# Spline layers of a graph network: states copied over partitions by 0/1 matmuls and multiplied by broadcast factors, in place of two turns

## What was changed

In the setup, the third factor is turned to rows of edges and stored in memory (`b2flat`, four values of 25,600). In each block, four matmuls with 0/1 matrices (`pick`) copy the 32 partitions of one group of `hs` over all 128 partitions, straight into `ptt`; SyncE loads the factors of the block into `b2`, each value broadcast over 32 partitions (4 loads a block, 256 KB written); VectorE multiplies the two from PSUM into `TT`. The row transpose, the spread and ScalarE's copy are gone. TensorE's list had the row transpose before the fourth product and the four transposes after it; now all four copies stand after it.

```diff
+        f2 = g["HDW"][0:HR, 0:4].rearrange("p b w c -> p (b w c)").rearrange("p (k h c) -> p k h c", k=KS, h=2)
...
+            for k2 in range(KS):
+                e.wait_ge(s["f2c"], k2 + 1)
+                e.dma_start(g["b2flat"][k2].rearrange("(h r c) -> r h c", h=2, c=P), f2[:, k2]).then_inc(s["f2s"], 16)
...
+                e.wait_ge(s["bk"], k2 + 1)
+                after(e, s["f2c"], k2 - 1)
+                for h in range(2):
+                    mm = e.transpose((pd, pd2)[k2 % 2][0:HR, h, :], g["basis"][:, 2, h * HR:(h + 1) * HR, k2], ident)
+                mm.then_inc(s["f2t"], 1)
...
+                e.wait_ge(s["f2t"], k2 + 1)
+                e.tensor_copy(f2[:, k2], (pd, pd2)[k2 % 2][0:HR, 0:2, :]).then_inc(s["f2c"], 1)
...
         Wk, Wl = sb(c, "Wk", [P, 16, F]), sb(c, "Wl", [P, F, 16])
         gx = sb(c, "gx", [P, 2, Q, F])
         v, lk, hs = sb(c, "v", [P, P]), sb(c, "lk", [P, P]), sb(c, "hs", [P, P])
-        T4, cf = sb(c, "T4", [P, Q, KS, F]), sb(c, "cf", [P, 2, Q, KS, KS])
+        b2, pick = sb(c, "b2", [P, 2, Q, P]), sb(c, "pick", [P, Q, P])
+        cf = sb(c, "cf", [P, 2, Q, KS, KS])
         TT, prod, msg = sb(c, "TT", [P, 2, Q, P]), sb(c, "prod", [P, 2, F, 16]), sb(c, "msg", [P, Q, F])
         yz, zv = sb(c, "yz", [P, 2, NB]), sb(c, "zv", [P, 2, NB])
         A, C = V[f"a{l - 1}"], V[f"c{l - 1}"]
...
             def store(i, k, j):
                 after(e, s["zy"], i + 1)
                 e.dma_start(g["yf"][bass.ds(i + l * BLOCKS, 1)].rearrange("b p c -> (b p) c"), zv[:, k]).then_inc(s[f"yo{k}"], 16)
-            staged(e, (0, load), (1, store))
+
+            def factors(i, k, j):
+                after(e, s["ttc"], i - 1)
+                for k2 in range(KS):
+                    e.dma_start(b2[32 * k2:32 * k2 + 32, k], g["b2flat"][k2].rearrange("(q b p) -> b q p", q=Q, p=P)[i].partition_broadcast(32)).then_inc(s[f"b2{k}"], 16)
+            staged(e, (0, factors), (0, load), (1, store))
             for k in range(2):
                 e.wait_ge(s[f"yo{k}"], 16 * (BLOCKS // 2))
 
         @block.tensor
         def _(e):
             e.wait_ge(s["wp"], 1)
+            e.wait_ge(s["pk"], 1 + Q)
 
             def dense(i, k, j):
                 after(e, s["zh"], i + 1)
...
                 e.matmul(px[:, :], BD[f"R{l - 1}"], at(HS, i), start=True, stop=False)
                 e.matmul(px[:, :], gx[:, k, :, :], ident, start=False, stop=True).then_inc(s["ex"], 1)
 
-            def rows(i, k, j):
+            def copies(i, k, j):
                 after(e, s["hs"], i + 1)
-                after(e, s["t4"], i)
-                e.transpose(pt[:, :], hs[:, :], ident).then_inc(s["t1"], 1)
-
-            def columns(i, k, j):
-                after(e, s["t4"], i + 1)
                 after(e, s["ttc"], i)
                 for q in range(Q):
-                    mm = e.transpose(ptt[:, q, :], T4[:, q].rearrange("p k f -> p (k f)"), ident)
+                    mm = e.matmul(ptt[:, q, :], pick[:, q, :], hs[:, :], start=True, stop=True)
                 mm.then_inc(s["tt"], 1)
 
             def product(q):
...
                 after(e, s["mw"], i)
                 e.transpose(pm[:, :], msg[:, :, :], ident).then_inc(s["m"], 1)
             tile = [(1, product(q)) for q in range(Q)]
-            staged(e, tile[0], (2, messages), *([(0, sources)] if l > 1 else []), tile[1], tile[2], (0, rows), tile[3], (0, columns),
+            staged(e, tile[0], (2, messages), *([(0, sources)] if l > 1 else []), tile[1], tile[2], tile[3], (0, copies),
                    (0, dense))
 
         @block.scalar
...
 
             def states(i, k, j):
                 after(e, s["ey"], i + 1)
-                after(e, s["t1"], i)
+                after(e, s["tt"], i)
                 after(e, s["hsd"], i)
                 e.activation(hs[:, :], lk[:, :], ACT.Identity, bias=C, scale=A).then_inc(s["hs"], 1)
-
-            def columns(i, k, j):
-                after(e, s["tt"], i + 1)
-                after(e, s["y"], Q * (i - 1))
-                e.copy(TT[:, k], ptt[:, :, :]).then_inc(s["ttc"], 1)
 
             def dense(i, k, j):
                 after(e, s["zr"], i + 1)
                 after(e, s["st"], i - 1)
                 after(e, s[f"yo{k}"], 16 * (j - 1))
                 e.activation(zv[:, k], pz[:, :], ACT.Identity, bias=V[f"b{l}"]).then_inc(s["zv"], 1)
-            staged(e, *([(1, layer), (1, states)] if l > 1 else []), (1, columns), (0, norm), (1, dense))
+            staged(e, *([(1, layer), (1, states)] if l > 1 else []), (0, norm), (1, dense))
 
         @block.vector
         def _(e):
+            e.memset(pick[:, :, :], 0.0).then_inc(s["pk"], 1)
+            e.wait_ge(s["pk"], 1)
+            for q in range(Q):
+                e.tensor_copy(pick[32 * q:32 * q + 32, q, :], g["groups"][32 * q:32 * q + 32, :]).then_inc(s["pk"], 1)
+
             def layer(i, k, j):
 
                 after(e, s["ev"], i + 1)
...
                     after(e, s["hs"], i + 1)
                     copy(e, at(HS, i), hs[:, :]).then_inc(s["hsd"], 1)
                 else:
-                    after(e, s["t1"], i)
+                    after(e, s["tt"], i)
                     copy(e, hs[:, :], at(HS, i)).then_inc(s["hs"], 1)
 
             def factors(i, k, j):
...
                 e.tensor_tensor(cf[:, k], bc(b1, KS), bc_mid(b0, KS), ALU.mult).then_inc(s["cf"], 1)
 
             def spread(i, k, j):
-                b2 = basis[:, 2].rearrange("p (q b) k -> p q b k", q=Q)[:, :, bass.ds(i, 1)].rearrange("p q b k -> p (q b) k")
-                after(e, s["t1"], i + 1)
-                after(e, s["tt"], i)
-                e.tensor_tensor(T4[:, :, :, :], bc_mid(pt[:, :].rearrange("p (q f) -> p q f", q=Q), KS), bc(b2, F), ALU.mult).then_inc(s["t4"], 1)
+                after(e, s[f"b2{k}"], 64 * j)
+                after(e, s["tt"], i + 1)
+                after(e, s["y"], Q * (i - 1))
+                e.tensor_tensor(TT[:, k], ptt[:, :, :], b2[:, k], ALU.mult).then_inc(s["ttc"], 1)
 
             def leaky(i, k, j):
                 after(e, s["zv"], i + 1)
```

More of the change, by code:

```diff
@@ L300, in setup @@
                               "wT wTc wc wcc sg cc cd raw prow row z zz pcol col cnt tt shift diff part ns prv rr rawb prowb rowb "
-                              "pcj colj pcb colb bwd trb trbc rev")
+                              "pcj colj pcb colb bwd trb trbc rev f2 f2t f2c f2s")
         zero = sb(c, "zero", [P, P])
@@ L357, in _ @@
             e.dma_start(tsh[0:1, 1, :], tt[HR - 1:HR, 0, :]).then_inc(s["shift"], 16)
+            for k2 in range(KS):
+                e.wait_ge(s["f2c"], k2 + 1)
+                e.dma_start(g["b2flat"][k2].rearrange("(h r c) -> r h c", h=2, c=P), f2[:, k2]).then_inc(s["f2s"], 16)
             e.wait_ge(s["flat"], 96)
+            e.wait_ge(s["f2s"], 16 * KS)
         @block.scalar
@@ L1043, in spline @@
     with ExitStack() as c:
-        s = sems(c, nc, f"sp{l}", "w wp " + GATHER + " yi0 yi1 yo0 yo1 ex ev lk ey hs hsd t1 t4 cf tt ttc y prod red m mw "
+        s = sems(c, nc, f"sp{l}", "w wp " + GATHER + " yi0 yi1 yo0 yo1 ex ev lk ey hs hsd pk b20 b21 cf tt ttc y prod red m mw "
                  "zh zr zv zl zy st ag")
-        px, pt = psum(c, "px", [P, P]), psum(c, "ptm", [P, P])
+        px = psum(c, "px", [P, P])
         ptt = psum(c, "ptt", [P, Q, P])
@@ L2065, in build @@
              "runs": [dram("runs", [EP + P, F]), dram("runs2", [EP + P, F])],
-             "srcflat": dram("srcflat", [EP]),
+             "srcflat": dram("srcflat", [EP]), "b2flat": dram("b2flat", [KS, EP]),
              "sameflat": dram("sameflat", [EP], BF16), "lastflat": dram("lastflat", [EP], BF16),
```

## What the kernel has to compute

```python
def _sconv(x, src, dst, basis, wi, W, R, b):
    z = jnp.einsum('nc,kco->nko', x, W)              # K3 = 64 kernels, C = 32
    msg = jnp.zeros((src.shape[0], W.shape[2]), x.dtype)
    for s in range(basis.shape[1]):
        msg = msg + basis[:, s, None] * z[src, wi[:, s]]
    agg = jax.ops.segment_sum(msg, dst, num_segments=n)
    agg = agg / jnp.clip(cnt, 1.0)[:, None]
    return agg + x @ R + b
...
x = _bn(_leaky(_sconv(patch_embs, src, dst, basis, wi, W1, R1, b1)) + patch_embs, g1, be1)
x = _bn(_leaky(_sconv(x, src, dst, basis, wi, W2, R2, b2)) + x, g2, be2)
x = _bn(_sconv(x, src, dst, basis, wi, W3, R3, b3) + x, g3, be3)
```

## The kernel as it stood

| what | value |
|---|---|
| time, median of 3 | 4666.35 us |
| profiled execution's own time | 4648.05 us |
| its span | 4646.3 us |
| busy in the span | PE 62%, DVE 71%, ACT 31%, POOL 57% |
| stretch 1351 to 1740 us (layer 1), busy | DVE 370.21, PE 301.08, ACT 94.68, POOL 62.34 us |
| stretch 1870 to 2320 us (layer 2), busy | DVE 401.86, PE 334.25, ACT 135.19, POOL 245.95 us |
| stretch 2440 to 2860 us (layer 3), busy | DVE 366.08, PE 320.82, ACT 136.88, POOL 249.40 us |
| granted TensorE clock there | 0.95, 0.96, 0.98 |
| mean busy share of the DMA engines there | 0.22, 0.41, 0.43 |

### Its profile

The page is one execution under the profiler, slowest core; times in us unless marked ns, Lnnn a source line. Parts: engine busy times, 40 slices in busy tenths (PEclk is TensorE's granted clock), DMA queues, the critical chain, the costliest instruction groups (busy, mean ns, idle before and its releaser), DMA issues. The chain is left out here.

```text
span 4646.3 us, 45856 instructions
## 1 busy us (share of the span) xinstructions
PE 2863.7 (62%) x11009; PEld 1624.3 (35%) x11009; DVE 3308.6 (71%) x7249; ACT 1453.3 (31%) x3059; POOL 2645.0 (57%) x2658
## 2 busy tenths in 40 slices
PE   1555554455457774677647777555477677577764
PEld 0444443222222223233233333333233233266654
DVE  3666665576679998798888898656588688666521
ACT  0455543333322222233223332223234343222221
POOL 1677776777731116555465665766455455466476
PEclk9655555676779998899989999756588788799756
DMA  6222322333332221444314443499664564398411
GB/s 178 41 46 43 47 43 32 91 99 102 100 82 67 67 62 29 63 65 65 60 32 69 71 70 52 43 62 66 53 79 79 53 80 77 47 62 62 45 36 30
DMA packets 385355, 296.29 MB, mean 64 GB/s; under 512 B 128914, under 2 KB 384308, under 8 KB 384535
## 3 DMA queue, kind: packets, MB, share of 16 engines
q0 software_dynamic: 92896, 35.52, 22.5%
q1 hardware_dynamic: 290078, 242.34, 17.9%
q10 hardware_dynamic: 2120, 15.49, 1.0%
HBM read 170.45 MB, written 137.73 MB: 66 GB/s over the span
## 5 line engine op out<-in xcount | busy, mean ns | idle before, releaser
L201 POOL DMA_INDIRECT gx<-runs,ptrI x600 | 570.8, 951 | 413.0 <-DVE hm L1788 186.0
L188 POOL DMA_INDIRECT gx<-runs,ptrI x600 | 572.1, 954 | 244.5 <-issue 149.3
L1120 PE MATMUL py<-Wl,TT 128*128 128x512 f32 x1200 | 630.8, 630 | 29.6 <-DVE prod L1210 29.6
L1067 POOL TENSOR_TENSOR zv<-zv,yz 128x500 f32<-128x500 f32 x150 | 186.7, 1245 | 614.9 <-DVE zv L1197 496.6
L1210 DVE TENSOR_TENSOR prod<-py,cf 128x512 f32<-128x512 f32 x600 | 409.1, 682 | 25.2 <-PE py L1120 23.3
L1219 DVE TENSOR_REDUCE msg<-prod 128x32 f32<-128x512 f32 x600 | 408.0, 680 | 20.6
L673 POOL DMA_INDIRECT table<-av,ai x200 | 324.4, 1622 | 125.4 <-DVE ai L858 77.1
L173 DVE RECIPROCAL sd<-sd 128x256 f32<-128x256 f32 (+1 forms) x150 | 222.3, 1482 | 114.5 <-ACT sd L110 114.1
L1120 PEld LDWEIGHTS py<-Wl,TT 128*128 128x128 f32 x1200 | 209.0, 203 | 241.5 <-ACT TT L1154 94.9
L665 POOL DMA_INDIRECT gx<-in_x,inI x200 | 198.2, 991 | 155.5 <-issue 150.3
L719 PE MATMUL ps<-MSG,G 100*128 100x257 bf16 (+2 forms) x1200 | 221.5, 370 | 88.3 <-ACT found L765 85.0
(11 more groups left out here) (387 smaller groups left out, 7583.4 us busy)
## 6 DMA issues: line engine op xcount, KB each, us to landing
yz<-yf SPq DMA_DIRECT2D x150, 250.0 KB, 2.8
yf<-zv SPq DMA_DIRECT2D x150, 250.0 KB, 2.4
runs<-ag SPq DMA_DIRECT2D x300, 64.0 KB, 1.9
gx<-runs,ptrI POOLq DMA_INDIRECT x1200, 5.5
row<-srcflat SPq DMA_DIRECT2D x200, 64.0 KB
xi<-xsd SPq DMA_DIRECT2D x100, 128.0 KB, 7.5
xsd<-x SPq DMA_DIRECT2D x100, 128.0 KB, 7.8
table<-in_x ACTq DMA_DIRECT2D x1, 12500.0 KB, 46.0
```

The costliest lines, as they stand in the source:

```text
L188: e.indirect_dma_start(dst[:, k, q, :], None, src, index_column(table, i, q)).then_inc(s[f"got{k}"], 16)
L201: e.indirect_dma_start(dst[:, r, q, :], None, src, index_column(table, i, q)).then_inc(s[f"got{r}"], 16)
L1067: e.tensor_tensor(zv[:, k], zv[:, k], yz[:, k], ALU.add).then_inc(s["zy"], 1)
L1120: e.matmul(py[bank[q]][:, :], TT[:, k, q, :], Wl[:, :, :], start=True, stop=True).then_inc(s["y"], 1)
```

## Measured

Change in run time: +3.4%.

The changed kernel takes 4824.45 us (median of 4 runs, 4817.92 to 4825.01), against 4665.83 us for the kernel before, now the median of four runs: the ratio is 1.0343, interval 1.0327 to 1.0359. The loss is 158.6 us.

The account below looks back on a forecast made before the run. It took VectorE, running almost without a break in the three layers, as the limit. Layer 1 +32, layer 2 swallowed, gathers +8, layer 3 -16, setup and starts +6 summed to +30 us; forecast 4692 us, range 4640 to 4740.

Parts of the forecast that it names:

- The multiply waits for the copies, 0.7 us in each block of layer 1: Layer 1: copies behind the fourth product end near 1509.0, VectorE is free at 1508.3; +32 us after small savings.
- In layer 2 that wait is swallowed by the idle time for the gathers: Layer 2: a wait of about 0.35 us a block disappears in VectorE's 0.41 us idle for gathered sources; no loss.
- The broadcasts delay the gathers, +8 us: Each block: the added 256 KB of broadcast loads may delay the gathers, +8 us.
- In layer 3 the add comes over 1 us earlier, -16 us: Layer 3: without the copy, ScalarE's bias step comes over 1 us earlier; idle 0.87 goes, 0.45 to 0.55 comes: -16 us.
- Setup and starts, +6 us: Setup and the starts of the layers: transposes, stores and first broadcasts add 6 us.
- The strongest way to the other side: Copies land before VectorE asks; layer 1 gains 5 us, layer 3 40 us: 4627 us. Faster by over 0.5%: chance 0.14.

## Looking back

### Why the prediction was wrong

The direction was right (slower), the size was not: +158.6 us came where the forecast of 4692 us meant +26, and 4824.45 us lies outside the range of 4640 to 4740 us. (The terms of the forecast add up to +30, which would be 4696 us.)

**The main cause is a loop through SyncE's queue that the prediction did not see.** SyncE issues the four broadcasts of the factors behind the store of a block and ahead of the next load of `yz`. The store waits for GpSimd's add, the issues take 1.9 us (at times 3.3), and the late `yz` delays ScalarE's two steps, VectorE's leaky step (layers 1 and 2 alone have it) and the next add, which releases the next store. In layer 1 a turn of this loop took 8.5 us in the median where a block had taken 7.77. With nothing changed but the load of `yz` issued ahead of the broadcasts, the kernel took 4739.5 us instead of 4824.4: 85 of the 158.6 us. By the profiled executions the three layers gained 24.4, 12.7 and 51.6 us. The failed step is the one that was left out: the broadcasts were counted as bytes (+8 us), never as time in the list of the engine that issues them, and what stands behind them in that list was not followed.

**"The multiply waits for the copies, 0.7 us in each block of layer 1": right.** In layer 1 VectorE idled 0.65 us a block before the factor multiply, since the copies stand behind the fourth product. Eight instructions took 1.05 us instead of the 1.3 forecast. With the load of `yz` first, when only this wait was left in layer 1, the layer cost 0.41 us a block over before (20 us; +32 was forecast). Moving the copies ahead of the fourth product removed the wait in layer 1: worth 27 us for the whole kernel once the load of `yz` went first, 11 us while the loop stood.

**"In layer 2 that wait is swallowed by the idle time for the gathers": wrong.** The wait was counted as 0.35 us a block and measured 0.66. Layer 2 lost 1.26 us a block, 61.9 us in all, and with the load of `yz` first it still lost 1.01. In the changed kernel the idle for the gathers did shrink, from 0.48 to 0.09 us a block, but 0.78 came before the leaky step, and the idle before the products grew from 0.24 to 0.53, with TensorE's granted clock down from 0.96 to 0.86. With the load of `yz` first the idle for the gathers was back, at 0.77. As the timelines read, it belongs to a chain of its own, from the leaky step over the add, the gathers and `px` to `lk`, which leaves nothing to absorb a wait once its steps get longer; no run shows that chain alone. With the load of `yz` first and the copies ahead of the fourth product, layer 2 kept 0.87 us a block over before. Leaving the broadcasts out too took 0.47 of it; keeping them and giving TensorE a filler matmul ahead of `px` took 0.53, as the granted clock rose from 0.88 to 0.99. The clock is thus shown as one cause; how far the two overlap stays open.

**"The broadcasts delay the gathers, +8 us": right in kind, too small.** Leaving out 192 of the 200 broadcasts of each layer was worth 12 us over the layers with the copies behind the fourth product (26.5 us by the medians of the whole kernel), and 31 us with the copies ahead of it (0.47 and 0.17 us a block in layers 2 and 3; 49 us for the whole kernel, by its ratios to before). These kernels also do without the issues, and in the second the clock rose as well, so the figures are upper bounds for the traffic.

The Trainium skill, "DMA: Bandwidth & Descriptors", in its rules for kernel authors, says that spreading DMAs over the issuing engines brings no bandwidth and only saves the issue time of the sequencer, as they all run on the same DMA engines. The traces agree that the engines are shared: loads from SyncE slowed gathers from GpSimd (in layer 2, with the copies early, 4.4 us to landing in the median with them, 4.1 without). No run here issued the broadcasts from another engine. The issue time, which the rule names last, was the costly part here, by its place ahead of the load of `yz` (85 us).

**"In layer 3 the add comes over 1 us earlier, -16 us": wrong as it stood, since `yz` came late; layer 3 lost 37.9 us.** The mechanism showed once the load went first: layer 3 then took 8.06 us a block against 8.34 before, 13.6 us less, with 0.07 us a block of idle for the gathers where 0.58 had been. The forecast had counted on ScalarE being free earlier, but its input was not there.

**"Setup and starts, +6 us": nearly.** The first factor multiply came 5.4 us later and the two gaps between layers grew by 2.9 and 1.8 us, 10.1 in all. The stages behind the layers, which the change does not touch, took 21 us more in the profiled execution; the profiled execution of before was itself 18 us shorter than the median of its kernel, so no cause is put on this.

**The strongest way to the other side,** copies that land in time and a gain, came true for layer 1 only with the load of `yz` first and the copies ahead of the fourth product: 7.56 us a block, 10 us less than before for the layer. The whole stayed 0.9% slower even then, by layer 2.

### What to carry to other kernels

A DMA that moves from nothing into an engine's list costs that engine its issue time, and everything behind it in the list comes later: look for the load behind it, follow who waits for that, and see whether the chain closes on the wait ahead of it. Put what closes a loop first and what has a block of slack last. Do not count on idle time of the busiest engine to absorb a new wait before checking that the chain that causes the idle does not run through the new wait, or through anything else that the change slows; that is how layer 2 reads here, though no run shows it alone.

### What the runs showed of the hardware

- One broadcast load (64 KB over 32 partitions) took 0.43 us in SyncE's queue in the median, four in a row 1.88 us. Now and then one took far longer (up to 1.98 us in layer 1), as in the four of 3.31 us. With four in a block that is over a fifth of a block's time (1.88 of 8.68 us).
- Four f32 transposes of 128x128 went as four instructions in 0.66 us; four f32 matmuls of the same shape as eight in 1.05 us. In this shape the 0/1 matmul costs twice the instructions and 1.6 times the time.
- TensorE's granted clock went with how its gaps lay, more than with how much it did. From 1950 to 2280 us, in layer 2, the kernel before waited for gathers 1.1 us on average (30.2 us in 27 waits), and the layer stood at 0.96; with the load of `yz` first and the copies early it was 1.9 us on average (34.0 us in 18), and 0.88, though TensorE had more instructions to do. The two `px` steps after a gap of 2.23 us went at a granted clock of 0.50, the lower level (1.2 GHz): 0.80 and 0.64 us instead of 0.39 each. One filler matmul of 128x512 a block brought 0.99, near the upper level (2.4 GHz), and waits of 0.8 us (13.3 us in 17). The Trainium skill, "TensorE: Matmul & The Clock Gate", in its section on HAM oscillation, describes a loop whose matmuls pause for a DMA and start each round throttled. The trace agrees in kind: the matmuls behind the 2.23 us pause ran throttled, while one block earlier, without the pause, they ran at 1.00.
- With the load of `yz` first and the copies early, layer 2 went in pairs of blocks: leaky steps (`zv`) at 2101.75, 2109.88, 2122.23 and 2130.36 us, so 8.1 and 12.3 us in turn, the long one where the gather came late. A mean per block hides this.
